# Mamba stage of an attention, Mamba and expert kernel: layer norm over tokens through TensorE transposes, the first projections placed before the sums of the steps, and the output products one half step later

## The diff under test

The layer norm turns each 512 tokens of X to token layout (a transpose per 128), ScalarE copies them to XT, VectorE takes mean and variance of each token by bn_stats and bn_aggr, ScalarE and VectorE make the inverse deviation, GpSimd normalises four 128x128 blocks, TensorE turns these back and ScalarE copies them to XH. Its first tiles are placed among the last steps of attention. The first front and front_z products of the state-space part come before the running sums, and the row sums before the other sums. In each half, the output products y_out and ScalarE's y_store and y_square of a half are issued in the next half, y_out behind turn and ahead of ssd.

```diff
-        SQ = [QF[:, 512 * i:512 * i + 512] for i in range(2)]
-        SD = [QF[:, 1024 + 512 * i:1536 + 512 * i] for i in range(2)]
+        STC = QF[:, 512:704].rearrange("p (c k) -> p c k", c=NK)
+        MVC = QF[:, 704:768].rearrange("p (c k) -> p c k", c=NK)
+        RSC = QF[:, 768:800]
+        TC = [AR[:, 12291 + 512 * i:12803 + 512 * i].rearrange("p (c n) -> p c n", c=GROUP) for i in range(2)]
...
-                pe.wait_ge(x1_done, (b + 1) * NQ + 1)
+                def to_tokens(t):
+                    pe.wait_ge(x1_done, b * NQ + t + 2)
+                    if t >= 2:
+                        pe.wait_ge(c_copied, b * NQ + t - 1)
+                    for n in range(4):
+                        i = pe.transpose(PS[:, t % 2, 128 * n:128 * n + 128],
+                                         X[:, t * QT + 128 * n:t * QT + 128 * n + 128], IDENT)
+                    i.then_inc(c_turned, 1)
+                def to_columns(t):
+                    pe.wait_ge(c_norm, (b * NQ + t + 1) * GROUP)
+                    if t >= 2:
+                        pe.wait_ge(c_columns, b * NQ + t - 1)
+                    for n in range(4):
+                        i = pe.transpose(PS[:, 2 + t % 2, 128 * n:128 * n + 128], TC[t % 2][:, n, :], IDENT)
+                    i.then_inc(c_back, 1)
+                def step_inputs(t):
+                    pe.wait_ge(c_columns, b * NQ + t + 1)
+                    for ct in range(4 * t, 4 * t + 4):
+                        i = mm(PS[:, 6, 8 * ct:8 * ct + 8], XH[:, 3 + 128 * ct:131 + 128 * ct],
+                               Wdt[:, :, :].rearrange("p d h -> p (d h)"), start=True, stop=True)
+                    i.then_inc(c_dt, 1)
+                for t in range(NQ + 3):
                     if t < NQ:
-                        if t >= 2:
-                            pe.wait_ge(c_dve, b * C_DVE + 2 * (t - 1))
-                        mm(PS[:, t % 2, :], CENTER, X[:, t * QT:t * QT + QT], start=True, stop=True).then_inc(c_pe, 1)
-                        pe.wait_ge(c_act, b * 3 * NQ + 3 * t + 1)
-                        mm(PS[:, 2 + t % 2, :], MEAN, SQ[t % 2], start=True, stop=True).then_inc(c_pe, 1)
-                        if t >= 2:
-                            pe.wait_ge(c_act, b * 3 * NQ + 3 * (t - 1))
-                        for n in range(4):
-                            i = pe.transpose(PS[:, 4 + t % 2, 128 * n:128 * n + 128],
-                                             X[:, t * QT + 128 * n:t * QT + 128 * n + 128], IDENT)
-                        i.then_inc(c_pe, 1)
-                    if t > 0:
-                        pe.wait_ge(c_dve, b * C_DVE + 2 * t)
-                        for n in range(4):
-                            ct = 4 * (t - 1) + n
-                            i = mm(PS[:, 6, 8 * ct:8 * ct + 8], XH[:, 3 + 128 * ct:131 + 128 * ct],
-                                   Wdt[:, :, :].rearrange("p d h -> p (d h)"), start=True, stop=True)
-                        i.then_inc(c_pe, 1)
-                pe.wait_ge(c_act, (b + 1) * 3 * NQ)
-                for n, lhs in enumerate(((LE, GE), (GT, LT), (ONES, ONES))):
-                    for d in range(2):
-                        i = mm(PS[:, n, 128 * d:128 * d + 128], lhs[d], DA[:, d, :, :].rearrange("p c h -> p (c h)"),
-                               start=True, stop=True)
-                        i.then_inc(cs_pe, 1)
-                for d, within in enumerate((LE, GE)):
-                    mm(PS[:, 3, 128 * d:128 * d + 128], DA[:, d, :, :].rearrange("p c h -> p (c h)"), within,
-                       start=True, stop=True).then_inc(cs_pe, 1)
-                wait_alone(pe, cs_act, (b + 1) * CS_ACT)
-                wait_alone(pe, d_init, (b + 1) * 2)
+                        to_tokens(t)
+                    if t == 1:
+                        denominators(NQ - 1)
+                    if 2 <= t < NQ + 2:
+                        to_columns(t - 2)
+                    if t == 2:
+                        project(NQ - 1)
+                    if t >= 3:
+                        step_inputs(t - 3)
+                def running_sums():
+                    pe.wait_ge(c_dve, (b + 1) * C_DVE)
+                    for d, within in enumerate((LE, GE)):
+                        mm(PS[:, 3, 128 * d:128 * d + 128], DA[:, d, :, :].rearrange("p c h -> p (c h)"), within,
+                           start=True, stop=True).then_inc(cs_pe, 1)
+                    for bank, lhs in ((2, (LE, GE)), (6, (GT, LT)), (7, (ONES, ONES))):
+                        for d in range(2):
+                            mm(PS[:, bank, 128 * d:128 * d + 128], lhs[d], DA[:, d, :, :].rearrange("p c h -> p (c h)"),
+                               start=True, stop=True).then_inc(cs_pe, 1)
                 def chunk(n, d):
...
                     ahead = 1 - d
                     if left >= d:
                         turn(n + d, ahead)
+                    if n - 1 + d > b * NK:
+                        y_out(n - 1 + d, ahead)
                     ssd(n, d)
                     if left > d:
                         front(n + d + 1, ahead)
@@ -715,23 +737,26 @@
                     if left > 0:
                         log_decays(n + 1, d)
                     y_turn(n, d, left == 0)
-                    y_out(n, d)
                 for d in range(2):
                     front(b * NK + 1, d, True)
                     front_z(b * NK + 1, d)
+                running_sums()
+                wait_alone(pe, cs_act, (b + 1) * CS_ACT)
+                wait_alone(pe, d_init, (b + 1) * 2)
+                turn(b * NK + 1, 0)
+                front(b * NK + 2, 0)
+                front_z(b * NK + 2, 0)
                 wait_alone(pe, cs_rows, 16 * 6 * (b + 1))
                 for d in range(2):
                     log_decays(b * NK + 1, d)
-                turn(b * NK + 1, 0)
-                front(b * NK + 2, 0)
-                front_z(b * NK + 2, 0)
                 for i in range(NK - 2):
                     for d in range(2):
                         half(b * NK + i + 1, d, 2)
                 for left in (1, 0):
                     for d in range(2):
                         half((b + 1) * NK - left, d, left)
+                y_out((b + 1) * NK, 1)
                 for d in range(2):
...
+                def tokens(t):
+                    act.wait_ge(c_turned, b * NQ + t + 1)
+                    A(XT[:, 4 * t:4 * t + 4, :].rearrange("p c n -> p (c n)"), PS[:, t % 2, :], ACT.Copy).then_inc(c_copied, 1)
+                def deviations(t):
+                    act.wait_ge(c_stats, (b * NQ + t + 1) * 2 * GROUP)
+                    A(RSC[:, 4 * t:4 * t + 4], MVC[:, 4 * t:4 * t + 4, 1], ACT.Sqrt, bias=EPS[:, 0:1]).then_inc(c_dev, 1)
+                def columns(t):
+                    act.wait_ge(c_back, b * NQ + t + 1)
+                    A(XH[:, 3 + t * QT:3 + t * QT + QT], PS[:, 2 + t % 2, :], ACT.Copy).then_inc(c_columns, 1)
+                for t in range(NQ + 2):
+                    if t < NQ:
+                        tokens(t)
+                    if 1 <= t <= NQ:
+                        deviations(t - 1)
                     if t >= 2:
-                        act.wait_ge(c_dve, b * C_DVE + 2 * (t - 1))
-                    A(SD[t % 2], PS[:, 2 + t % 2, :], ACT.Sqrt, bias=EPS[:, 0:1]).then_inc(c_act, 1)
-                    act.wait_ge(c_pe, b * 4 * NQ + (4 * t + 2 if t else 3))
-                    A(XT[:, 4 * t:4 * t + 4, :].rearrange("p c n -> p (c n)"), PS[:, 4 + t % 2, :], ACT.Copy).then_inc(c_act, 1)
-                act.wait_ge(c_dve, b * C_DVE + 2 * NQ + 2)
+                        columns(t - 2)
+                act.wait_ge(c_dve, b * C_DVE + 2)
                 A(TMP2, TMP2, ACT.Exp).then_inc(cs_act, 1)
                 act.wait_ge(cs_act, b * CS_ACT + 1)
                 A(TMP2, TMP2, ACT.Ln, bias=ONES[:, 0:1]).then_inc(cs_act, 1)
...
+                def y_rest(n, d):
+                    i = (n - 1) % NK
+                    c = i if d == 0 else NK - 1 - i
+                    y_store(n, d, slice(c, c + 1))
+                    y_square(n, d, slice(c, c + 1))
                 def half(n, d, left, c):
+                    before = n - 1 + d
+                    if before > b * NK:
+                        y_rest(before, 1 - d)
                     if left > 0:
                         front_silu(n + 1, d)
                     if left > d:
@@ -942,23 +991,24 @@
                         decays(n + 1, d)
                     if left > d:
                         front_z(n + d + 1, 1 - d)
-                    y_store(n, d, c)
-                    y_square(n, d, c)
                 for d in range(2):
                     front(b * NK + 1, d)
-                    front_z(b * NK + 1, d)
-                for step in (decays, front_silu):
+                decays_of_chunks()
+                for step in (front_z, front_silu):
                     for d in range(2):
                         step(b * NK + 1, d)
                 front(b * NK + 2, 0)
```

(97 more changed lines are left out.)

## The program it belongs to

```python
h_in = x + attention(group_norm(x))          # layer 0, 4 heads, 4096 tokens of 128 channels
t = to_tokens(h_in)
# layer 1: layer norm of each token, then a state-space model in both directions
def _ln_t(v, eps=1e-5):
    m = jnp.mean(v, axis=-1, keepdims=True); s = jnp.var(v, axis=-1, keepdims=True)
    return (v - m) / jnp.sqrt(s + eps)
def _mamba3(x, ...):
    z, xbc, dt = split(x @ in_proj)
    xbc = silu(causal convolution of 4 taps over xbc + conv_b)
    xh, Bm, Cm = split(xbc)
    dt = softplus(dt + dt_bias)
    y = _ssd(xh, dt, A, Bm, Cm) + xh * D     # chunks, running sums of dt * A, carried state
    yg = y * silu(z)
    return yg * rsqrt(mean(yg * yg) + EPS) * norm_w @ out_proj
t = t + (_mamba3 forwards + _mamba3 on the reversed tokens)(_ln_t(t))
t = t + mixture of 8 experts, best 2 (_ln_t(t))
```

## Baseline

| | before |
|---|---|
| median of 3 runs | 6325.26 us |
| the profiled execution, its own time | 6326.06 us |
| its span in the profile | 6324.1 us |
| PE busy | 5709.3 us, 90% |
| DVE busy | 4848.2 us, 77% |
| ACT busy | 3988.3 us, 63% |
| POOL busy | 3923.7 us, 62% |
| mean granted TensorE clock | 0.924 |
| chain that ended last | PE 71%, DVE 10%, ACT 10% |

### One profiled run, no edit

How to read it: one execution, slowest core, us unless ns; L and a number is a source line. 1 busy time by engine, 2 the same in 40 slices (tenths; PEclk the granted TensorE clock), 3 DMA queues, 4 the chain that set the end, 5 groups by cost and what they waited for, 6 DMA issues and landing times.

```text
span 6324.1 us, 86358 instructions
## 1 busy us (share of the span) xinstructions
PE 5709.3 (90%) x29244; PEld 2456.7 (39%) x29244; DVE 4848.2 (77%) x10232; ACT 3988.3 (63%) x8996; POOL 3923.7 (62%) x2909
## 2 busy tenths in 40 slices
PE   6999988997999998899799999889979999978987
PEld 1222225664322222566432222256642222225664
DVE  7888827887788882788788888278868888827885
ACT  1788774654288877566428787755633878765654
POOL 1888883553188888355319888745531988864543
PEclk7999997997799999899779999999977999998997
DMA  2455550000155554000015555400002555530000
GB/s 57 105 114 113 110 107 15 1 1 1 41 110 112 116 110 100 15 1 1 1 48 116 112 112 109 92 15 1 1 1 55 118 110 112 113 80 2 1 1 14
DMA packets 80936, 386.58 MB, mean 61 GB/s; under 512 B 20328, under 2 KB 33520, under 8 KB 39024
## 3 DMA queue, kind: packets, MB, share of 16 engines
q0 software_dynamic: 46080, 335.56, 25.1%
q1 hardware_dynamic: 34416, 45.50, 2.8%
HBM read 10.86 MB, written 8.39 MB: 3 GB/s over the span
## 4 chain that ended last, share of the span: by engine, by line
PE 71%; DVE 10%; ACT 10%; DMA 3%; issue 2%; POOL 2%; SPq 0%; ACTq 0%; POOLq 0%; DVEq 0%
PE PS L545 14%; PE PS L572 13%; PE PS L522 12%; DVE SM L1252 5%; PE PS L647 4%; PE PS L773 3%; PE PS L680 3%; PE PS L701 3%; PE PS L677 3%; ACT AR L904 3%; PE PS L682 3%; PE PS L685 2%; PE PS L670 2%; DVE XT L1451 2%; DMA XH<-AR 2%
## 5 line engine op out<-in xcount | busy, mean ns | idle before, releaser
L866 ACT ACTIVATE AR<-PS,SM 128x512 f32<-128x512 f32 x4096 | 2486.6, 689 | 830.7 <-PE PS L572 796.9
L1252 DVE TENSOR_REDUCE SM<-PS 128x1 f32<-128x512 f32 x4096 | 2530.1, 682 | 377.9 <-PE PS L522 376.9
L522 PE MATMUL PS<-KST,QST 96*128 96x512 f16 x3072 | 1296.1, 425 | 21.2 <-issue 17.8
L1070 POOL TENSOR_TENSOR AR<-AR 128x2048 f32<-128x2048 f32 x304 | 1180.7, 3884 | 61.2 <-ACT AR L866 36.9
L1070 POOL TENSOR_TENSOR XH<-XH,AR 128x2048 f32<-128x2048 f32 x304 | 1179.3, 3879 | 59.1 <-ACT AR L866 34.7
L572 PE MATMUL PS<-QST,KST 98*128 98x512 f16 x3072 | 1136.0, 385 | 71.4 <-ACT AR L866 69.3
L545 PE MATMUL PS<-AR,XT 128*32 128x512 f32 x8192 | 1092.5, 605 | 16.2 <-ACT SM L851 14.8
L572 PEld LDWEIGHTS PS<-QST,KST 98*128 98x128 f16 x3072 | 287.8, 97 | 1070.8 <-ACT AR L866 880.0
L1087 POOL TENSOR_SCALAR AR<-AR,ConvW 128x128 f32<-128x128 f32 x512 | 303.3, 604 | 638.7 <-ACT AR L902 638.7
L1355 DVE SCALAR_TENSOR_TENSOR AR<-PS,ConvW,AR 128x128 f32<-128x128 f32 x1536 | 420.8, 345 | 142.7 <-ACT AR L904 142.7
L522 PEld LDWEIGHTS PS<-KST,QST 96*128 96x128 f16 x3072 | 303.5, 99 | 575.5 <-DVE SM L1252 375.7
(11 more groups left out here) (236 smaller groups left out, 8693.8 us busy)
## 6 DMA issues: line engine op xcount, KB each, us to landing
AR<-AR POOLq DMA_DIRECT2D x160, 1024.0 KB, 6.9
XH<-AR POOLq DMA_DIRECT2D x160, 1024.0 KB, 7.0
KST<-AR SPq DMA_DIRECT2D x96, 128.0 KB, 2.4
QST<-QS SPq DMA_DIRECT2D x288, 32.0 KB, 1.9
X<-x SPq DMA_DIRECT2D x16, 512.0 KB, 7.9
out<-AR SPq DMA_DIRECT2D x4, 2048.0 KB, 6.3
SM<-QS SPq DMA_DIRECT2D x96, 32.0 KB, 1.8
QST<-MR SPq DMA_DIRECT2D x48, 4.0 KB, 1.7
```

Of the source, the lines that this page charges most:

```text
L522: mm(PS[:, c % NM, :], QST[t % 3][0:QROWS, h, 128 * qs:128 * qs + 128], KST[0:QROWS, h, kg * 512:kg * 512 + 512], start=True, stop=True).t ...
L866: A(PR[:, (t * NK + kt) % SLOTS, h, :], PS[:, SCORES + (t * UNITS + u) % NS, :], ACT.Exp, scale=SC[:, 2:3]).then_inc(probs_ready, 1)
L1070: g_.tensor_tensor(ACCP[t % 2], ACCP[t % 2], probs, ALU.add).then_inc(pool_added, 1)
L1252: v.tensor_reduce(MX[t % 2][:, h * 4 + qs, kg:kg + 1], PS[:, PLACE["max", t, n] % NM, :], AX.X, ALU.max).then_inc(wide_done, 1)
```

## Timing with the edit

The changed kernel takes 6089.65 us (median of 4 runs, 6086.44 to 6094.23), against 6324.32 us of the kernel before beside it (6322.5 to 6327.88).

The account below looks back on a forecast made before the run. TensorE was taken to pace the chunk loop, with VectorE close behind, and a four-operation chain the layer norm. Sum: 6325 - 108 (loop) - 88 (norm) - 20 (row sums) = 6109 us; predicted 6110 us, range 6030 to 6215.

Parts of the forecast that it names:

- the delayed product finds its copy done: Chunk loop: y_out issued a half later finds ScalarE's copy of the turned y done; TensorE sets the pace.
- only 0.42 of 0.62 us a half would be won: Chunk loop: turn comes sooner behind VectorE's state update, nearly 6.2 us work per half; about 108 us saved in all.
- the layer norm, from the last residual of attention to the step inputs: Layer norm: 51.6 us an image falls to about 30 us, saving 22 an image, 88 us in all.
- a tile of the norm takes 4 us: Layer norm: GpSimd's four blocks of about 0.6 us bound a tile at 2.4 us; turns, copies and moments make 4.
- the last projection would be held 3 us by the first turn back: End of attention: the last projection waits behind to_columns(0), some 3 us.
- sums of rows first, and projections during the wait for them: Before the chunk loop: row sums go to DMA first, projections and taps fill the wait; about 5 us an image, 20 in all.
- The way to a slower kernel: New orders couple the halves, VectorE and ScalarE waiting on each other: +102 us against norm's -60, about 6365 us; slower 0.05.

## Looking back

### Why the time came out near the forecast, and what of the sum was wrong

The main cause of the outcome is the output product of the chunk loop, issued one half later. Before, TensorE turned y, waited 0.62 us for ScalarE to copy it, and only then multiplied it, in each of 256 halves, 155.7 us in all. After, the next chunk's turn stands between, the wait is 3.8 us in all, and a half takes 6.21 in place of 6.90 us, which is 179 us. With the products and ScalarE's stores and squares alone put back the kernel took 6270.98 us, 181 us more than the changed one; with them alone moved in the kernel before it took 6158.49 us, 172 us less than the kernel before beside it. Of the 235 us this is about three quarters.

- *That the delayed product finds its copy done, and that TensorE paces the loop:* right. TensorE is 99.5% busy in the steady loop, from 91%.
- *That only 0.42 of 0.62 us a half would be won, 108 us, because VectorE would hold the turn back:* wrong, the largest error of the sum. It measured 0.70 us, 179 us. VectorE was priced at nearly 6.2 us of work a half; that is the period of 6.90 us less its two longest waits in the half, 0.49 and 0.22 us. By its busy time it is less: 225.94 us in 260 before, 6.0 us a half, and 247.66 us after the change, 5.9 us a half. That leaves about 0.3 us of slack below the new period, and the turn has no wait at all. Another 0.10 us a half came from four products behind the turn, which take a mean of 288 ns in place of 314 ns, which the sum did not have.
- *That the layer norm, from the last residual of attention to the step inputs, goes from 51.6 to about 30 us and saves 22 us an image, 88 us in all:* wrong, 13.4, 7.8, 5.8 and 6.1 us in the four images, 33 us in all by the trace. The mechanism was right, since the 3.35 us reciprocals went and 0.14 us ones came, and so nearly was the length after, 32.2 to 32.6 us. The term that was mis-sized most is the length before: 51.6 us is the first image's, which ran at a mean granted clock of 0.67 with TensorE busy for 41.2 us; the other three took 43.0, 44.0 and 44.1 us at 0.81 to 0.86 with the same 128 matmuls busy for 32.7 to 33.5 us and VectorE for 33 us as in the first. That takes 24 us from the sum. With the output products alone moved, which leaves the norm as before, the third image took the 51.6 us, at 0.67, and the others 42.0 to 44.0 us, so it is not a matter of the first image. The other large part is the last residual, next point.
- *That a tile of the norm takes 4 us, with GpSimd's four blocks at 2.4 us:* the tile right by luck, 32.2 us for eight. A block was priced at 0.6 us, from one with a single scalar a partition; with two it takes 0.795 us, 3.13 us a tile. And a wait was not seen: the inverse of a tile stood in VectorE's program behind the moments of the next one, which wait for that tile's copy, and, for the first tile, behind the last denominators. GpSimd waited 64.1 us in all. With the inverses and roots alone issued first the kernel took 6039.88 us, 50 us less than the changed kernel, GpSimd's wait was 19.4 us and the stage took 26.1 us.
- *That the last projection would be held 3 us by the first turn back:* right in kind, 5.3 us in size in the first image (949.96 against 944.65 for the residual). Counted from the last product of attention the residual came 6.1, 2.9, 5.7 and 5.7 us later, 20 us in all. It too hung on the late inverse; with that early it came at 942.73.
- *That sums of rows first, and projections during the wait for them, bring 20 us:* right in size, with the intervals of the two ratios overlapping. With the old order put back the kernel took 6109.73 us, 20 us more.
- *The way to a slower kernel, that the new orders couple VectorE and ScalarE:* it did not happen. Before the change VectorE's taps waited 0.49 us a half for ScalarE; afterwards all their idle time was 6.6 us in 42 halves, 0.16 us each.

So that the total came out within 20 us was luck: about 71 us too little for the loop and about 55 us too much for the norm nearly cancelled, with the start of the loop about as forecast. The two large terms were off by factors of about 1.7 and 2.7.

The granted clock is no part of the gain in the loop: it is 1.00 in the steady window before and after, the 2.4 GHz level. In the norm it fell: from the last residual to the step inputs it was 0.67, 0.86, 0.81 and 0.81 in the four images before and 0.50 to 0.55 after, so that most of its turns ran at the 1.2 GHz level, at 1.06 to 1.12 us for four of 128x128 against 0.60 us at the higher one. TensorE had been busy there for 32.7 to 41.2 us of 43.0 to 51.6 us before and for 22.3 to 23.9 us of 32.2 to 32.6 us after. What the changed norm would take at the higher level no run shows. The Trainium skill says in "TensorE: Matmul & The Clock Gate", What's actually happening, that the throttled state is the default and activity releases it. The trace agrees with that in part: the stage in which TensorE had less to do ran at the lower clock, but between 960 and 975 us of the kernel before TensorE was busy for 13.63 of 15 us and the granted clock stayed at 0.50.

The Trainium skill says in "VectorE: DVE Perf Modes", First, the fixed hardware budget, that the reciprocal is an iterative divide that repeats its step. The trace of the kernel before fits that, with 3.35 us for the reciprocal of 128x512 beside 0.69 us for the product of the same shape; that the repeats make the price no run shows.

### What to carry to other kernels

When the engine that sets the pace repeats one small wait for another engine's copy, give it independent work between the two and issue the dependent product a step later; price it by the whole wait, and check the other engines by their busy time in a steady window, not by period less visible waits. Before a stage of one image is multiplied by the number of images, read it in every image: here it took 51.6 us in one and 43.0 to 44.1 us in the others. In a pipeline over tiles, issue the short operation that finishes a tile ahead of the one that opens the next, on every engine in the chain: here a 0.14 us reciprocal in the wrong place cost 50 us. The Trainium skill's advice in "Perfetto Trace Analysis", Optimization Strategy, to find the gaps of the engine concerned and the instruction that will end them, is what shows both, and the traces here bear it out.

### What the runs showed of the hardware that was not expected

- GpSimd's tensor_scalar of 128x128 float32 took 0.795 us with two scalars a partition (subtract, then multiply) and about 0.60 us with one (multiply); the two read different buffers as well.
- VectorE's bn_stats on 128x128 took a mean of 0.279 us and bn_aggr 0.157 us, so the moments of 512 tokens cost about 1.4 us from first start to last end.
- Four like products on TensorE took a mean of 288 or 314 ns with the same shapes and clock, according to whether the output products or the small products of the turn ran just before them; the difference lies in the first two, 0.39 against 0.49 us for the pair.
- In one execution the same layer norm took 51.6 us in one image, at a mean granted clock of 0.67, and 43.0 to 44.1 us in the other three, at 0.81 to 0.86.
